# A graph network on one core: the edge table in two halves, records blanked on ScalarE, and the order of the first loads

## The chip, the cores and the metric

The kernel runs on one core of a Trainium2 chip. The metric is the device time of one execution in microseconds (us). Runs are compared by their medians.

## What is computed

Four layers work on a graph of 3125 nodes with 128 features each and 103,125 edges; edges are sorted by destination. Cut to what matters:

```python
src, dst = edge lists (50,000 random edges, both ways, and one loop per node), sorted by dst
x = layernorm(x + L0(x))   # agg = segment_sum(x[src], dst); relu((x + agg) @ W1 + b1) @ W2 + b2 + x @ Wres + bres
x = layernorm(x + L1(x))   # twice: h + mean over incoming edges, then two linear maps and relu
x = layernorm(x + L2(x))   # four times: x += 0.1 * tanh(x @ A.T + bias + sum of norm[e] * (x @ Wphi.T)[src[e]])
x = layernorm(x + L3(x))   # relu(segment_sum((x @ W + b)[src] + edge_attr @ We + be, dst))
```

The program doesn't rely on the input's shape of graph: a flag word is made during the setup (weights too large, edges not sorted by destination, too many edges at one node, and so on), and if any flag is set every engine takes a slow general path in place of the fast one. With these inputs the fast path runs.

## The kernel before

The 3125 nodes stand as 125 rows of 25 columns: node number = 25 * row + column, and each of the 25 columns ("chunks") holds 125 nodes. For each chunk the kernel builds dense matrices of 125 x 3125 edge counts and edge weights, out of one-hot vectors that TensorE multiplies (lines 1710 to 1720). These matrices go to DRAM and are read back in every later layer. So the program has a **setup**, which makes for every node a record of its up to 64 incoming edges, a **build** of the 25 pairs of matrices, and **seven rounds** of matrix products with them.

This case is about the setup, the first 56 us or so. Its steps, with the lines of the kernel before:

- **SyncE (SP)** issues the direct transfers in program order: first destinations of blocks (L412), edge pairs (L414) and edge weights (L415); then it waits for the converted table and stores it to DRAM as `edge_table` (L417); then it waits for the window gather and loads the two copies of the destination list for the order check, `here` and `after` (L421, 403 KB each), the node features x (L424, 1400 and 162.5 KB), and 20 loads of weights and biases (L427 to L438).
- **VectorE (DVE)** finds the window of the destination list in which each row's edges begin, converts edge pairs and weights into the table rows (L672, L673), searches the first edge of every node (L686 to L693, four searches of 8 chunks), runs the order check (L696 to L698: subtract, minimum, compare), blanks four record arrays (L705, L706), and then works the gathered records in six batches (`records`, L719 to L730), of 3, 3, 5, 5, 5 and 4 chunks. Between the batches stand the folding of weights (L743 to L751, which needs all weight loads), the lower halves of x (`x_lower`, L735), and a flag's check. At the end it copies the mode word (L781), which every engine waits for, and the build begins.
- **GpSimd (POOL)** issues 25 indirect gathers, one per chunk (L573). The gather of a chunk reads for each of 125 nodes the 64 table rows (768 B) from its first edge. The gathers start when the table's store has landed and the first search is done.
- **ScalarE (ACT)** has parts of every batch (`record_hi`, L1152 and L1155; `record_w1`, L1161), the squares of x for a flag (L1168), the upper halves of x (L1181), and the copies of the transposed records out of PSUM (L1197, L1200).
- **TensorE (PE)** transposes the records with an identity matrix (`record_rows`, L1401), beginning when three batches are done.

A batch i on VectorE waits for its gathers (`sd_in[i]`), for `record_hi(i)` and then for `record_w1(i)` of ScalarE. Semaphores order everything by hand; no scheduler moves an instruction.

Of the kernel before, what the change touches and what calls it, by code (L numbers as in the profile page):

```python
# [23 lines left out]
F16 = mybir.dt.float16  # L24
# [56 lines left out]
TILES = EP // 128  # L81
ORDERED = -(-EDGES // 128)
# [20 lines left out]
def build_program(nc, x, edge_pairs, edge_w, dst_blocks, edge_feats, w, out):  # L103

    ctx = ExitStack()
    with ctx:
# [3 lines left out]
        def sem(name):  # L110
            return ctx.enter_context(nc.semaphore(name))
# [65 lines left out]
        def at(off, parts, shape, dt=F32):  # L177
            size = 4 if dt in (F32, I32, U32) else 2
            n = 1
            for s in shape:  # L180
                n *= s
            assert off % 4 == 0 and off + n * size <= ARENA, (off, shape)
            v = arena[0:parts, off // 4:off // 4 + -(-n * size // 4)]
            if dt != F32:
                v = v.bitcast(dt)[:, 0:n]
            names = "abcde"[:len(shape)]
            if len(shape) > 1:
                v = v.rearrange(f"p ({' '.join(names)}) -> p {' '.join(names)}",
                                **{names[i]: shape[i] for i in range(1, len(shape))})
            return v  # L190
# [18 lines left out]
        rec = [at(o, NP, [2 * NC + 1, SLOTS], F16) for o in (6400, 12928, 40000, 46528)]  # L209
# [97 lines left out]
        table_in = sem("table_in")  # L307
# [103 lines left out]
        def _(sp):  # L411
            sp.dma_start(blk_first, dst_blocks[:, 0:1].rearrange("(p a) o -> p (a o)", a=BT4),  # L412
                         allow_slow_non_contiguous=True).then_inc(first_in, 16)
            sp.dma_start(t_pairs, edge_pairs.rearrange("(p t) c -> p t c", t=TILES)).then_inc(table_in, 16)  # L414
            sp.dma_start(t_w, edge_w.rearrange("(p t) -> p t", t=TILES)).then_inc(table_in, 16)  # L415
            sp.wait_ge(table_ok, 1)
            sp.dma_start(table.rearrange("(p t) c -> p t c", t=TILES), t_rows).then_inc(table_out, 16)  # L417
            sp.wait_ge(win_in, 16)
# [3 lines left out]
            rows = x.rearrange("(p c) f -> p c f", c=NC)  # L422
            for a, z in ((0, 112), (112, NP)):
                sp.dma_start(Xn[a:z, :, :], rows[a:z]).then_inc(x_in, 16)  # L424

            for k, t in Wn.items():
                sp.dma_start(t[:, :], w[k]).then_inc(w_in, 16)  # L427
            for i, k in enumerate(RAW):
                sp.dma_start(raw_w[:, i, :], w[k]).then_inc(w_in, 16)
# [110 lines left out]
        def _(pool):  # L540
# [28 lines left out]
            pool.wait_ge(table_out, 16)  # L569
# [78 lines left out]
        def _(dve):  # L648
# [22 lines left out]
            dve.wait_ge(table_in, 32)  # L671
            v.tensor_scalar(t_rows[:, :, 0:2], t_pairs, -float(MID), None, ALU.add)  # L672
            v.tensor_copy(t_rows[:, :, 2], t_w).then_inc(table_ok, 1)  # L673
# [21 lines left out]
            dve.wait_ge(order_in, 32)  # L695
            link(v.tensor_tensor(after, after, here, ALU.subtract))  # L696
            link(v.tensor_reduce(flags[:, 0:1], after, AX, ALU.min))
            link(v.tensor_scalar(flags[:, 0:1], flags[:, 0:1], 0.0, None, ALU.is_lt))  # L698
# [3 lines left out]
            dve.wait_ge(table_out, 16)  # L702
# [36 lines left out]
            records(1)  # L739
            records(2)  # L740
# [404 lines left out]
        def _(act):  # L1145
# [26 lines left out]
            record_w1(0)  # L1172
            act.wait_ge(x_in, 32)
            x_square(0)
            x_square(1)
            record_hi(1)
            record_w1(1)
            record_hi(2)
            x_square(2)
# [189 lines left out]
        def _(pe):  # L1369
# [36 lines left out]
            pe.wait_ge(ident_ok, 1)  # L1406
            for b in range(4):
                record_rows(b)
# [444 lines left out]
```

## Time and profile before

| | us |
|---|---|
| median of 3 runs (lowest, highest) | 1078.72 (1075.72, 1081.35) |
| the profiled execution, its own time | 1076.68 |
| its span from the first to the last instruction | 1074.9 |
| TensorE busy in the span | 1002.1 |
| mode word ready, setup ends | about 54.4 |

Times in the rows below are counted from the first instruction of the profiled execution. A row of the timeline names its start, its length, engine, line, operation, output and input, and in brackets the idle time of that engine just before it with what ended it. An instruction's length includes its start-up, so that two in a row may overlap on paper. The execution's own time is 1.8 us more than its span.

### The profile page before, as it was taken

The page shows a single profiled execution, that of the slowest core. Times are in us where ns is not written, and L with a number is a line of the kernel's source. Part 1 is how long each engine was busy: PE and PEld are TensorE (multiplying, and loading weights), DVE is VectorE, ACT ScalarE, POOL GpSimd, SP SyncE. Part 2 cuts the span into 40 slices and gives each one's busy share as a digit, 9 for nine tenths or more (in the row PEclk, how much of TensorE's full clock was granted, in tenths as well). Part 3 has the DMA queues.
Part 4 walks back from the last instruction along what each step waited for, and adds up shares of the span by engine and source line. Part 5 has one row for each costly group of instructions (what it writes and reads, how often), then busy time and mean ns, then how long its engine had stood idle before and what let it go on. Part 6 is the DMA issues. An engine that isn't in the chain of part 4 may idle for free.

```text
span 1074.9 us, 24651 instructions
## 1 busy us (share of the span) xinstructions
PE 1002.1 (93%) x10246; PEld 596.3 (55%) x10246; DVE 521.0 (48%) x1025; ACT 275.7 (26%) x561; POOL 90.0 (8%) x108
## 2 busy tenths in 40 slices
PE   0479999999999999999999999999999999999997
PEld 0367777777546556444465444564445644447454
DVE  7899999975422344211242332242233434345434
ACT  0889999995200000100000000000000001112100
POOL 4610000002131200000000000000000000000100
PEclk9999999999999999999999999999999999999999
DMA  8338778879898847887669786598765997745951
GB/s 254 83 100 342 322 323 345 328 323 375 259 363 338 319 183 287 334 330 265 233 244 418 284 312 244 194 409 335 299 243 207 355 387 267 300 154 210 417 207 34
DMA packets 60044, 301.61 MB, mean 281 GB/s; under 512 B 10634, under 2 KB 14620, under 8 KB 56413
## 3 DMA queue, kind: packets, MB, share of 16 engines
q1 hardware_dynamic: 56650, 291.26, 70.7%
q0 software_dynamic: 3344, 9.67, 2.8%
q8 instruction: 32, 0.52, 0.2%
q14 instruction: 18, 0.15, 0.0%
HBM read 238.05 MB, written 62.87 MB: 280 GB/s over the span
## 4 chain that ended last, share of the span: by engine, by line
PE 87%; DVE 3%; issue 3%; ACT 3%; POOL 1%; DMA 1%; ACTq 0%; DVEq 0%; SPq 0%
PE ps L1598 49%; PE ps L1591 19%; PE ps L1693 6%; PE ps L1720 6%; PE ps L1510 2%; PE ps L1554 2%; PE ps L1541 2%; POOL arena L573 1%; ACT arena L1272 1%; ACT arena L1271 1%; DVE arena L805 1%; DMA edge_table<-arena 1%; DMA arena<-in_edge_w 0%; PE ps L1449 0%; DVE arena L801 0%
## 5 line engine op out<-in xcount | busy, mean ns | idle before, releaser
L1598 PE MATMUL ps<-arena 125*128 125x500 f32 (+2 forms) x700 | 267.8, 537 | 0.0
L1598 PE MATMUL ps<-arena,parts_even 125*128 125x500 f32 (+2 forms) x700 | 267.5, 537 | 0.0
L1598 PEld LDWEIGHTS ps<-arena,parts_even 125*128 125x128 f32 x700 | 130.5, 188 | 125.8 <-issue 111.3
L1598 PEld LDWEIGHTS ps<-arena 125*128 125x128 f32 x700 | 130.3, 188 | 124.9 <-issue 110.4
L965 DVE TENSOR_TENSOR arena<-ps,arena 128x500 f32<-128x500 f32 (+2 forms) x28 | 17.4, 623 | 296.9 <-PE ps L1598 296.9
L1356 ACT ACTIVATE arena<-arena,bcol 128x500 f32<-128x500 f32 (+2 forms) x28 | 18.7, 667 | 482.4 <-DVE arena L968 482.4
L1591 PE MATMUL ps<-arena 125*128 125x500 f16 (+3 forms) x700 | 137.7, 352 | 1.0 <-DVE arena L965 0.9
L1271 ACT ACTIVATE arena<-ps 128x450 f16<-128x450 f32 (+1 forms) x187 | 116.2, 621 | 9.9 <-PE ps L1720 9.9
L1720 PE MATMUL ps<-arena 64*128 64x52 f16 (+1 forms) x6300 | 97.3, 176 | 18.5 <-ACT arena L1272 14.4
L801 DVE TENSOR_TENSOR arena<-arena 128x5376 f16<-128x5376 f16 (+1 forms) x38 | 110.8, 2914 | 0.0
L1272 ACT ACTIVATE arena<-ps 128x450 f32<-128x450 f32 (+1 forms) x187 | 109.5, 586 | 0.0
L1720 PEld LDWEIGHTS ps<-arena 64*128 64x128 f16 x6300 | 86.8, 93 | 35.9 <-ACT arena L1272 17.6
L1591 PEld LDWEIGHTS ps<-arena 125*128 125x128 f16 (+1 forms) x700 | 66.9, 96 | 66.9 <-issue 1.4
L1693 PE MATMUL ps<-arena,parts_even 125*128 x630 | 78.9, 270 | 0.9 <-issue 0.9
L613 POOL DMA_INDIRECT arena<-in_edge_feats,ptr x25 | 23.7, 948 | 660.4 <-DVE S L1026 472.6
L1591 PE MATMUL ps<-arena,parts_even 125*128 125x500 f16 (+3 forms) x350 | 69.3, 352 | 0.0
L1693 PEld LDWEIGHTS ps<-arena,parts_even 125*128 125x128 f16 x630 | 55.6, 96 | 8.9 <-issue 1.2
L1361 ACT ACTIVATE std<-mv,eps_col 125x4 f32<-125x4 f32 (+2 forms) x21 | 6.2, 297 | 194.3 <-DVE mv L817 194.3
L1591 PEld LDWEIGHTS ps<-arena,parts_even 125*128 125x128 f16 (+1 forms) x350 | 33.5, 96 | 31.7 <-issue 0.5
L805 DVE TENSOR_TENSOR arena<-arena 128x2184 f16<-128x2184 f16 (+1 forms) x38 | 48.4, 1273 | 0.0
L1401 PE MATMUL ps<-ident,arena 125*128 125x63 f16 x200 | 9.1, 219 | 32.8 <-DVEq L731 32.8
L880 DVE TENSOR_TENSOR arena<-ps,brow 125x512 f32<-125x512 f32 (+2 forms) x14 | 8.9, 634 | 46.3 <-PE ps L1510 46.3
(190 smaller groups left out, 731.9 us busy)
## 6 DMA issues: line engine op xcount, KB each, us to landing
arena<-weight_mats SPq DMA_DIRECT2D x20, 3250.0 KB, 11.6
arena<-weight_mats SPq DMA_DIRECT2D x20, 3000.0 KB, 10.1
arena<-count_mats SPq DMA_DIRECT2D x15, 3125.0 KB, 17.6
weight_mats<-arena SPq DMA_DIRECT2D x25, 1562.5 KB, 8.0
count_mats<-arena SPq DMA_DIRECT2D x25, 781.2 KB, 3.9
arena<-weight_mats SPq DMA_DIRECT2D x4, 2437.5 KB, 8.7
arena<-weight_mats SPq DMA_DIRECT2D x4, 2250.0 KB, 8.2
arena<-count_mats SPq DMA_DIRECT2D x3, 2343.8 KB, 13.0
```

The costliest lines, as they stand in the source:

```text
L613: nc.gpsimd.indirect_dma_start(attrs[c % 3].rearrange("p s t -> p (s t)"), None, feats_v, bass.IndirectOffsetOnAxis(ptr8[:, c:c + 1], 1)). ...
L801: v.tensor_tensor(hot_hi[u][:, e, :].rearrange("p t (a j) -> p t a j", j=2), numbers(iota_hi, n, 128), code(hi_c[:, bass.ds(q, 1), t0:t0 + ...
L805: v.tensor_tensor(hot_lo[u][:, 1:3, e, :].rearrange("p k t m -> p t k m"), eq.unsqueeze(2).to_broadcast([128, n, 2, LO]), both.unsqueeze(2 ...
L1271: s.activation(halves(stg_c), sums_of(u, 0), ACT.Copy).then_inc(counts_out, 1)
L1272: s.activation(halves(stg_w), sums_of(u, 1), ACT.Copy).then_inc(weights_out, 1)
L1510: ins = t.matmul(o, a, b[:, :], start=(i == 0 and not (general and r == 7)), stop=(i == len(terms) - 1), skip_group_check=(general and r = ...
L1541: t.matmul(ps[:, 4 + q % 2, 0:z - a], WT["L2_W"][:, :], XT[:, a:z], start=True, stop=True).then_inc(s2_done, 1)
L1554: ins = t.matmul(ps[0:NP, 2 + q % 2, c * D:c * D + D], XT[:, k:k + NP], WT["L2_Wphi"][:, :], start=True, stop=True)
L1591: ins = t.matmul(o, lhs, rhs, start=(not loop and k == 0 and j == 0), stop=(not loop and k == NC - 1 and j == 1))
L1598: ins = t.matmul(o, xs[:, k, :], rhs, start=(k == 0), stop=(k == NC - 1))
L1693: ins = t.matmul(o, parts_even[:, j, k, :], counts[:, :, k, :], start=(k == 0 and j == 0), stop=(k == NC - 1 and j == 1), skip_group_check ...
L1720: ins = t.matmul(ps[:, bank + j, o + (LO if a else 0):o + 2 * LO], hot_hi[step][rows, e, :], hot_lo[step][rows, a:z, e, :], start=(T == UN ...
```

## The change

- The edge pairs, edge weights and the table's store are cut into two halves of 405 columns. SyncE issues four loads; VectorE converts the first half when its two loads have landed, and then the second; each half is stored by itself. Whoever needs the table waits for both stores.
- Six weight loads (`RAW`) are issued right behind the stores. The loads of x, then those of the order check, and behind them the rest of the weights and biases, wait for the first batch of gathers (`sd_in[0]`). The wait on the window gather is gone.
- The blanking of the record arrays' even rows goes from VectorE (four memsets) to ScalarE (four activations with scale 0, behind both table stores). TensorE waits for them. VectorE keeps four small memsets.
- The order check on VectorE stands behind the second batch of records. On ScalarE the second batch comes ahead of the squares of x, and the third square ahead of the third batch.

```diff
-            sp.dma_start(t_pairs, edge_pairs.rearrange("(p t) c -> p t c", t=TILES)).then_inc(table_in, 16)
-            sp.dma_start(t_w, edge_w.rearrange("(p t) -> p t", t=TILES)).then_inc(table_in, 16)
-            sp.wait_ge(table_ok, 1)
-            sp.dma_start(table.rearrange("(p t) c -> p t c", t=TILES), t_rows).then_inc(table_out, 16)
-            sp.wait_ge(win_in, 16)
+            for i in range(2):
+                ts = slice(HALF[i], HALF[i + 1])
+                sp.dma_start(t_pairs[:, ts], edge_pairs.rearrange("(p t) c -> p t c", t=TILES)[:, ts]).then_inc(table_in[i], 16)
+                sp.dma_start(t_w[:, ts], edge_w.rearrange("(p t) -> p t", t=TILES)[:, ts]).then_inc(table_in[i], 16)
+            for i in range(2):
+                ts = slice(HALF[i], HALF[i + 1])
+                sp.wait_ge(table_ok, i + 1)
+                sp.dma_start(table.rearrange("(p t) c -> p t c", t=TILES)[:, ts], t_rows[:, ts]).then_inc(table_out, 16)
+            for i, k in enumerate(RAW):
+                sp.dma_start(raw_w[:, i, :], w[k]).then_inc(w_in, 16)
+            sp.wait_ge(sd_in[0], 16 * REC_AT[1])
...
-            dve.wait_ge(table_in, 32)
-            v.tensor_scalar(t_rows[:, :, 0:2], t_pairs, -float(MID), None, ALU.add)
-            v.tensor_copy(t_rows[:, :, 2], t_w).then_inc(table_ok, 1)
+            for i in range(2):
+                ts = slice(HALF[i], HALF[i + 1])
+                dve.wait_ge(table_in[i], 32)
+                v.tensor_scalar(t_rows[:, ts, 0:2], t_pairs[:, ts], -float(MID), None, ALU.add)
+                v.tensor_copy(t_rows[:, ts, 2], t_w[:, ts]).then_inc(table_ok, 1)
...
-                v.memset(r_[:, 0:2 * NC, :].rearrange("p (c z) s -> p c z s", z=2)[:, :, 0, :], 0.0)
                 v.memset(r_[:, 2 * NC, :], 0.0)
...
+            act.wait_ge(consts, 1)
+            act.wait_ge(table_out, 32)
+            for o in REC_OFF:
+                s.activation(at(o, NP, [2 * NC + 1, SLOTS // 2])[:, 0:2 * NC, :].rearrange("p (c z) s -> p c z s", z=2)[:, :, 0, :],
+                             self_hi[:, :].unsqueeze(2).to_broadcast([NP, NC, SLOTS // 2]), ACT.Copy, scale=0.0).then_inc(rec_blank, 1)
...
             pe.wait_ge(ident_ok, 1)
+            pe.wait_ge(rec_blank, len(rec))
```

How the moves stand on the engines. On SyncE, the transfers behind the edge loads; before, from the table's store on (`in_dst_blocks 128x806` are the order check's two loads, `in_x` is x, `in_L_...` are weights):

```order
L417 DMA edge_table<-arena 128x2430
L421 DMA arena<-in_dst_blocks 128x806 x2
L424 DMA x_buf<-in_x 112x3200
L424 DMA x_buf<-in_x 13x3200
L427 DMA sb_L_W<-in_L_W 128x128 x2
```

and now, where the wait for the first batch of gathers stands ahead of the first row with `in_x`:

```order
L424 DMA edge_table<-arena 128x1215 x2
L426 DMA arena<-in_L_W1a 128x128
L426 DMA arena<-in_L_W2a 128x128
L426 DMA arena<-in_L_W1b 128x128
L426 DMA arena<-in_L_W2b 128x128
L426 DMA arena<-in_L_W 128x128
L426 DMA arena<-in_L_Wphi 128x128
L430 DMA x_buf<-in_x 112x3200
L430 DMA x_buf<-in_x 13x3200
L433 DMA arena<-in_dst_blocks 128x806 x2
L435 DMA sb_L_W<-in_L_W 128x128 x2
```

Six weight loads moved ahead, x and the order check's loads changed places, and all of them moved behind a wait. On VectorE, before, between the last search and the first batch of records:

```order
L696 TENSOR_TENSOR arena<-arena 128x806
L697 TENSOR_REDUCE flags<-arena 128x1
L698 TENSOR_SCALAR flags<-flags 128x1
L699 TENSOR_TENSOR flags<-arena,dval 125x1
L703 MEMSET arena 128x1
L705 MEMSET arena 125x25x32
```

and now, from the last row of the second batch to the first of the third (it is `in_dst_blocks` that L744 waits for):

```order
L733 TENSOR_TENSOR arena<-arena 125x3x63
L744 TENSOR_TENSOR arena<-arena 128x806
L745 TENSOR_REDUCE flags<-arena 128x1
L746 TENSOR_SCALAR flags<-flags 128x1
L722 TENSOR_TENSOR arena<-arena,dmid 125x320
```

The three instructions of the check moved from a place ahead of all batches to one between the second and the third. On ScalarE, now, the start of its program (L1167 blanks the records, L1181 squares x):

```order
L1167 ACT_TABLE_LOAD
L1167 ACTIVATE arena<-self_hi 125x25x32 x4
L1159 ACTIVATE arena<-arena,magic_col 125x189
L1162 ACTIVATE arena<-arena,magic_col 125x3x63
L1174 ACTIVATE arena<-arena 125x3x63
L1159 ACTIVATE arena<-arena,magic_col 125x189
L1162 ACTIVATE arena<-arena,magic_col 125x3x63
L1174 ACTIVATE arena<-arena 125x3x63
L1181 ACTIVATE arena,x_squares<-x_buf 125x896 x3
L1159 ACTIVATE arena<-arena,magic_col 125x315
```

The blanking came in ahead of the first batch, the load of the function table moved behind the same waits with it, and the three squares stand together behind the second batch.

## Rows read from the trace of the kernel before

**Rows 1.** Page, part 1: busy time by engine.

```profile
PE 1002.1 (93%) x10246; PEld 596.3 (55%) x10246; DVE 521.0 (48%) x1025; ACT 275.7 (26%) x561; POOL 90.0 (8%) x108
```

**Rows 2.** Stretch 14.57 to 25.74: busy by engine, TensorE's clock, DMA share, GB/s.

```profile
14.57:25.74 11.17, 0.00 (x0) 0.00 (x0) 10.37 (x30) 0.00 (x0) 8.47 (x9) 1.00 1.07 261
```

**Rows 3.** Timeline of VectorE, 0 to 56 us.

```profile
7.25 1.01 DVE L672 TENSOR_SCALAR arena<-arena 128x1620 f32<-128x1620 int32 x1 [1.98 <-DMA arena<-in_edge_w]
...
10.56 0.81 DVE L686 CAST arena<-arena 128x1280 f32<-128x1280 int32 x1
...
13.38 0.16 DVE L693 TENSOR_SCALAR ptr<-ptrf 128x8 int32<-128x8 f32 x1
...
19.54 0.99 DVE L696 TENSOR_TENSOR arena<-arena 128x806 int32<-128x806 int32 x1
...
21.77 0.16 DVE L699 TENSOR_TENSOR flags<-arena,dval 125x1 f32<-125x1 f32 x1
...
25.74 0.41 DVE L719 TENSOR_TENSOR arena<-arena,dmid 125x192 f32<-125x192 f32 x1
...
29.19 0.40 DVE L719 TENSOR_TENSOR arena<-arena,dmid 125x192 f32<-125x192 f32 x1 [0.97 <-DMA arena<-edge_table,ptr]
...
31.80 0.58 DVE L719 TENSOR_TENSOR arena<-arena,dmid 125x320 f32<-125x320 f32 x1
...
34.84 0.48 DVE L730 TENSOR_TENSOR arena<-arena 125x315 f16<-125x315 f32 x1
...
37.48 0.57 DVE L719 TENSOR_TENSOR arena<-arena,dmid 125x320 f32<-125x320 f32 x1
...
41.63 0.49 DVE L730 TENSOR_TENSOR arena<-arena 125x315 f16<-125x315 f32 x1 [1.00 <-ACT arena L1161]
...
50.82 0.48 DVE L719 TENSOR_TENSOR arena<-arena,dmid 125x256 f32<-125x256 f32 x1
```

**Rows 4.** Timeline of SyncE's queue, 0 to 56 us.

```profile
8.89 0.33 SPq L417 DMA_DIRECT2D edge_table<-arena  x1
9.96 1.62 SPq L421 DMA_DIRECT2D arena<-in_dst_blocks  x2
11.62 1.13 SPq L424 DMA_DIRECT2D x_buf<-in_x  x2
...
27.38 0.25 SPq L438 DMA_DIRECT2D be_row<-in_L_be  x1
```

**Rows 5.** Timeline of GpSimd, 0 to 56 us.

```profile
14.83 0.95 POOL L573 DMA_INDIRECT arena<-edge_table,ptr  x1 [8.16 <-DMA edge_table<-arena]
...
17.33 0.95 POOL L573 DMA_INDIRECT arena<-edge_table,ptr  x1 [0.30 <-issue]
...
21.65 0.95 POOL L573 DMA_INDIRECT arena<-edge_table,ptr  x1 [0.30 <-issue]
...
47.92 1.03 POOL L573 DMA_INDIRECT arena<-edge_table,ptr  x1 [0.30 <-issue]
```

**Rows 6.** Timeline of ScalarE, 0 to 56 us.

```profile
0.75 1.28 ACT L1152 ACT_TABLE_LOAD   x1 [0.75 <-PEq L1845]
25.74 0.54 ACT L1152 ACTIVATE arena<-arena,magic_col 125x189 f32<-125x189 f32 x1 [23.71 <-DMA arena<-edge_table,ptr]
...
26.93 0.93 ACT L1168 ACTIVATE arena<-x_buf 125x896 f16<-125x896 f32 x1
...
34.27 2.85 ACT L1181 ACTIVATE parts_even<-x_buf 125x3200 f16<-125x3200 f32 x1
...
39.26 0.99 ACT L1200 ACTIVATE arena<-ps 128x1008 f16<-128x1008 f32 x1
...
50.60 0.63 ACT L1152 ACTIVATE arena<-arena,magic_col 125x252 f32<-125x252 f32 x1 [0.66 <-DMA arena<-edge_table,ptr]
```

**Rows 7.** DMA queues, 16 to 20 us: packets, MB, share; q0 has no row.

```profile
q1 hardware_dynamic: 91, 1.15, 105.3%
```

**Rows 8.** DMA queues, 20 to 22 us.

```profile
q0 software_dynamic: 42, 0.11, 25.1%
```

More of the change, by code:

```diff
@@ L81 @@
 TILES = EP // 128
+HALF = (0, TILES // 2, TILES)
 ORDERED = -(-EDGES // 128)
@@ L208, in build_program @@
         w_slots = at(0, NP, [NC, SLOTS])
-        rec = [at(o, NP, [2 * NC + 1, SLOTS], F16) for o in (6400, 12928, 40000, 46528)]
+        REC_OFF = (6400, 12928, 40000, 46528)
+        rec = [at(o, NP, [2 * NC + 1, SLOTS], F16) for o in REC_OFF]
         hiR, loR, w1R, w2R = (r_[:, 1:, :].rearrange("p (c z) s -> p c z s", z=2)[:, :, 0, :] for r_ in rec)
@@ L306, in build_program @@
         before_ok = sem("before_ok")
-        table_in = sem("table_in")
+        table_in = [sem(f"table_in{i}") for i in range(2)]
+        rec_blank = sem("rec_blank")
         table_ok = sem("table_ok")
@@ L413, in _ @@
                          allow_slow_non_contiguous=True).then_inc(first_in, 16)
-            sp.dma_start(t_pairs, edge_pairs.rearrange("(p t) c -> p t c", t=TILES)).then_inc(table_in, 16)
-            sp.dma_start(t_w, edge_w.rearrange("(p t) -> p t", t=TILES)).then_inc(table_in, 16)
-            sp.wait_ge(table_ok, 1)
-            sp.dma_start(table.rearrange("(p t) c -> p t c", t=TILES), t_rows).then_inc(table_out, 16)
-            sp.wait_ge(win_in, 16)
+            for i in range(2):
[9 more added lines that the diff above has]
+            sp.wait_ge(sd_in[0], 16 * REC_AT[1])
+            rows = x.rearrange("(p c) f -> p c f", c=NC)
+            for a, z in ((0, 112), (112, NP)):
+                sp.dma_start(Xn[a:z, :, :], rows[a:z]).then_inc(x_in, 16)
             flat = dst_blocks.rearrange("a b -> (a b)")
@@ L568, in _ @@
             table_v = table.rearrange("(a b) t -> a (b t)", b=SLOTS)
-            pool.wait_ge(table_out, 16)
+            pool.wait_ge(table_out, 32)
             for c in range(NC):
@@ L693, in _ @@
                 v.tensor_scalar(ptr8[:, cs], ptrf[:, cs], float(FE), None, ALU.mult).then_inc(ptr_ok, 1)
[L695 to L698, printed above, removed]
             v.tensor_tensor(flags[0:NP, 5:6], win[0:NP, WIN - 1:WIN], dval[0:NP, NC:NC + 1], ALU.is_lt)
             last = SLOTS - 1
-            dve.wait_ge(table_out, 16)
+            dve.wait_ge(table_out, 32)
             v.memset(code_base, -1.0)
             for r_ in rec:
-                v.memset(r_[:, 0:2 * NC, :].rearrange("p (c z) s -> p c z s", z=2)[:, :, 0, :], 0.0)
                 v.memset(r_[:, 2 * NC, :], 0.0)
@@ L739, in _ @@
             records(1)
+            dve.wait_ge(order_in, 32)
+            link(v.tensor_tensor(after, after, here, ALU.subtract))
+            link(v.tensor_reduce(flags[:, 0:1], after, AX, ALU.min))
+            link(v.tensor_scalar(flags[:, 0:1], flags[:, 0:1], 0.0, None, ALU.is_lt))
             records(2)
@@ L1172, in _ @@
             record_w1(0)
+            record_hi(1)
+            record_w1(1)
             act.wait_ge(x_in, 32)
@@ L1175, in _ @@
             x_square(1)
-            record_hi(1)
-            record_w1(1)
+            x_square(2)
             record_hi(2)
-            x_square(2)
             record_w1(2)
```

5 lines of the change are left out of this document (removed).

## The prediction

> **What bounds the kernel now.** I read the page first: TensorE is busy for 1002.1 of 1074.9 us [rows 1], so the long rounds are full and the change, which touches the setup alone, can give only what the setup gives. In the setup TensorE waits; between 14.57 and 25.74 us it runs nothing while VectorE is busy for 10.37 of 11.17 us [rows 2]. Then I followed the setup's engines along their timelines. There are two chains that end nearly together. The first is GpSimd's: 25 gathers, the first at 14.83 when the table's store has landed (it waited 8.16 us for that), the last issued from 47.92 to 48.95 [rows 5], and its data seen by ScalarE at 50.60 [rows 6]. The second is VectorE's: it works batch after batch and takes up the sixth batch at 50.82 [rows 3]. So at the sixth batch, behind which stands the mode word that all engines wait for, VectorE comes 0.2 us after the data. An earlier gather stream alone gives 0.2 us; VectorE has to come earlier too. VectorE's chain from 25.74 on has two waits: 0.97 us for the second batch's data, and 1.00 us in the fourth batch, at 41.63, for ScalarE's `record_w1` [rows 3]. ScalarE gets there late since it starts the 2.85 us of upper halves (L1181) only at 34.27 [rows 6], behind its part of the third batch.
>
> **The sum is made** against the profiled execution, 1076.68 us. Whatever moves the mode word moves the end by as much, since everything behind it waits for it.
>
> **Step 1, the table in halves.** The edge loads have landed at about 7.23, when VectorE begins; it converts until the store is issued at 8.89 [rows 3, 4], so 1.6 us. With the first half done while the second is landing, some 0.8 us of this stays behind the second landing, so 0.8 us is saved. The store took from 8.89 until the gathers began at 14.83, 5.9 us at most [rows 4, 5], and the loads for the order check and x were issued on top of it from 9.96 on [rows 4], which now they aren't. Lower bound for what is left of it: half, 2.95 us; upper bound: all of it. From 8.1 on that puts its landing between 11.0 and 14.0. But the gathers need the first search as well, ready at 13.54, after a cast that began at 10.56 [rows 3], as soon as VectorE came to it; the window it casts had landed at 9.96, when SyncE's wait for it ended [rows 4]. VectorE now comes 0.8 us earlier, at 9.8, while the window's gather now shares the engines with the first half's store and may land up to 1 us later. So the search is ready between 12.9 and 13.9, and the first gather starts there too, not at 14.83: 0.9 to 1.9 us earlier. I take 13.5, that is 1.3 us earlier, in the middle, since both bounds are about as far. With the same 25 issues the last data come at about 49.3.
>
> **Step 2, the first batch and what was cleared from its way.** Before, the third gather was issued by 18.28 and its data came at 25.74, 7.5 us later [rows 5, 6]: from 16 to 20 us the queue of the direct loads held the 16 engines and the gathers' queue moved no packet, and from 20 to 22 it had a quarter [rows 7, 8]. For the last batch, with no loads beside it, the same way took 1.65 us (48.95 to 50.60) [rows 5, 6]. Now x waits for the first batch, so it lands at about 16.95 + 1.65 = 18.6, 7 us earlier. VectorE saves the order check ahead of it, 2.2 us (19.54 to 21.77), and with the four memsets most of the 4.0 us from there to 25.74 [rows 3], and is ready at about 20. So the first batch, 2.5 us, lies between 20 and 22.5 instead of at 25.74. ScalarE had been idle for 23.71 us ahead of its first batch [rows 6]; a table load of 1.28 us and four activations of 800 columns at 0.83 each, from the 0.93 for 896 columns [rows 6], 4.6 us in all, go from 13.5 to 18.1 and hide there. If ScalarE were late by up to 1 us, the first batch would still be done long before the second's data. All of this costs nothing, but it also gains nothing by itself: the second batch decides.
>
> **Step 3, the second batch.** Its last gather was issued by 22.60 [rows 5], now 21.3. Bounds for its data: 23 with free engines, 29.2 as before. SyncE issues x at 18.7, and with 1.6 MB at the 261 GB/s of the busy stretch [rows 2] it fills the engines from about 19.4 to 25.5, in which the gathers' queue stands still as in [rows 7]. Then the two gathers share with the order check's loads. I take 27.5, nearer to the late bound, because these rows show the same neighbours. VectorE works the second batch in 2.5 us, until 30.0.
>
> **Step 4, the order check in its new place.** Its loads, 0.83 MB, are queued behind x, and all gathers of the while go beside them, about 0.6 MB: 3.0 MB from 19.4 at 261 GB/s ends at 30.9, at 300 GB/s at 29.4. I take 30.4. VectorE, which executes in order, waits there, and the third batch is queued behind it; the check takes 2.2 us, so the third batch begins at 32.6 instead of 31.80 [rows 3], and with its 3.5 us (31.80 to 35.32) ends at 36.1: **0.8 us later than before**. On TensorE the transposes of the records wait for this; ScalarE took the first of them only at 39.26 [rows 6], 3.9 us behind the batch, so there is room for 0.8 us.
>
> **Step 5, what absorbs it.** Behind the third batch VectorE needs 2.2 us for the weights' folding, which waits for all weight loads. SyncE took 16.0 us from x (11.62) to the end of its last issue (27.63) [rows 4]; less six loads moved ahead at 0.57 each (1.13 for two [rows 4]), plus 1.6 for the order check's two, and from 18.7 on, that ends at 32.9, landed by about 35, just under 36.1. The fourth batch then reaches its wait for ScalarE 0.8 us later, at 41.4 instead of 40.6, and ScalarE is there at 41.6 if it starts the 2.85 us of L1181 at 34.27 as before. It does nearly that: the third batch's product is done by VectorE at about 33.8, and ScalarE has by then done its part of the second batch (1.2 us, as from 25.74 to 26.93 [rows 6]) and three squares of about 1 us, so 31.7, and `record_hi(2)`, some 1.3 us for five chunks; `record_w1(2)` ends at about 34.2. So the wait shrinks from 1.00 to 0.2 us and VectorE goes on at 41.63 as before. It reaches the sixth batch at 50.8 as before, now 1.5 us after its data.
>
> **The sum:** +0.8 for the order check on VectorE's chain, -0.8 in the wait for ScalarE, and the 1.3 us that the gathers gain end in a wait for VectorE: **0.0 us**, bounds -1.3 (all steps at the good end) and +2.2 (below). That is 1076.7 in the profiled execution. The median of the runs shown is 2.0 above that execution, and its lowest run 1.0 below it; the forecast for a median stands between, 1077.5.
>
> **Rivals.**
>
> The gain comes through: the second batch lands by 26, so its work ends by 28.5, the order loads have landed by 29, and the third batch's data, 1.3 us earlier, decide. Then ScalarE and VectorE are both 1.3 us earlier down to the sixth batch (49.5), where the data (49.3) are just in time: -1.3 us, 1075.4, or 1076.2 as a median. For it speaks that the gathers did get a share as soon as the load of x thinned out [rows 8]; against it [rows 7]. The Trainium skill bears on this: DMA: Bandwidth & Descriptors, section Queues, rings and completion order, says that each engine takes turns between its queues, packet by packet. By that the gathers would not stand still beside x, and this rival would be the forecast; the trace shows no packet of theirs up to 20 us, though the third of them had been issued by 18.28 [rows 5, 7].
>
> It gets slower, through the order check: if its loads land at 32.9 and not at 30.4, VectorE waits 2.4 us longer there with four batches queued behind. The stretch's mean of 261 GB/s already includes the gathers, but more of them may come (0.77 MB instead of 0.6), and the landing lies behind the last packet, by up to the 1.65 us of a gather's whole way; with 1.2 of it, 19.4 + 12.3 + 1.2 = 32.9. From a landing at about 30.6 on, the 1.00 us of the old wait is used up and every microsecond is one of the kernel: +2.2 us, 1078.9, or 1079.7 as a median. The weights, 2 us behind, would come late together with it. For it speaks that the loads that started at 9.96 now start at 18.7, nearly 9 us later, while VectorE's need comes only 2 us later.
>
> The halves don't do what they are for: the gathers still start at 14.8, since window, loads and stores run on the same engines. Then the second batch lands as in step 3 or 1 us later, and the end is where the sum has it or 0.5 later, 1077.2. The Trainium skill speaks for this one: DMA: Bandwidth & Descriptors, section Rules for kernel authors, advises against cutting one transfer into two that share the 16 engines. It weighs a transfer alone; here VectorE's 0.8 us lie between the halves.
>
> **How the numbers follow.** Chances: no net change 0.45, the gain 0.25, the late order check 0.25, halves without effect 0.05. All of them lie within 0.25% of the time before, while the three runs before spread over 5.6 us, 0.5%. A difference under 0.5% (5.4 us) is about what a measurement of this kernel can't tell from no change. For faster by over that, the gain and a scatter of four more microseconds would have to come together: 0.03. For slower by over that, the order check's loads or the weights would have to be 3 us later than in the rival, with the scatter: 0.04. Range for the median: from the lowest run less the gain and a little (1074) to the highest run plus a part of the rival's 2.2 (1082).
>
> **What the profile after would show.** Step 1: first gather between 12.9 and 13.9. Step 2: the first batch on VectorE at about 20, ScalarE's blanking over before it. Step 3: second batch at 27 to 28. Step 4: VectorE's subtraction (L744) with an idle time ahead of it that ends with a transfer of the destination list. Step 5: the wait for ScalarE in the fourth batch gone or under 0.3 us, the sixth batch at 50.8 with its data there since 49.3. The forecast is wrong if the sixth batch begins before 50 or after 51.8, or if a gather that runs longer than the usual 0.95 us moves the data behind VectorE.

## The result: slower by 0.43%

| | before | after |
|---|---|---|
| median of 8 runs, us (lowest, highest) | 1079.05 (1075.72, 1081.83) | 1083.36 (1079.39, 1084.78) |
| profiled execution, us | 1076.68 | 1084.31 |
| its span, us | 1074.9 | 1082.5 |
| mode word written, us from the span's start | 54.27 | 58.51 |

The ratio of the medians is 1.0043, with a 95% interval of 1.0026 to 1.006. That is within the 0.5% which the prediction set as hard to tell from no change, but the interval lies clear of 1. The forecast was no net change, and the median after is 1.4 us above its range. The setup ends 4.24 us later, and the medians differ by 4.3 us. Of the 7.6 us between the two spans, the other 3.4 us lie in the build, in a wait of TensorE and a lower clock behind it, which the kernel before shows too in its second profile (e7, last section).

VectorE's timeline of the kernel after (start us, us, engine, line, operation, out<-in, count, the idle time before it and what ended it) is the counterpart of [rows 3]; L719 is now L722, L730 is L733, L693 is L701, and the check's L696 is L744:

```profile
7.83 1.00 DVE L680 TENSOR_SCALAR arena<-arena 128x810 f32<-128x810 int32 x1 [0.71 <-DMA arena<-in_edge_w]
...
11.09 0.83 DVE L694 CAST arena<-arena 128x1280 f32<-128x1280 int32 x1 [0.16 <-DMA arena<-in_dst_blocks,win_ati]
...
13.93 0.16 DVE L701 TENSOR_SCALAR ptr<-ptrf 128x8 int32<-128x8 f32 x1
...
20.53 0.47 DVE L722 TENSOR_TENSOR arena<-arena,dmid 125x192 f32<-125x192 f32 x1
...
31.20 0.41 DVE L722 TENSOR_TENSOR arena<-arena,dmid 125x192 f32<-125x192 f32 x1 [8.13 <-DMA arena<-edge_table,ptr]
...
34.96 1.00 DVE L744 TENSOR_TENSOR arena<-arena 128x806 int32<-128x806 int32 x1 [1.28 <-DMA arena<-in_dst_blocks]
...
37.21 0.57 DVE L722 TENSOR_TENSOR arena<-arena,dmid 125x320 f32<-125x320 f32 x1
...
45.94 0.48 DVE L733 TENSOR_TENSOR arena<-arena 125x315 f16<-125x315 f32 x1
...
55.07 0.49 DVE L722 TENSOR_TENSOR arena<-arena,dmid 125x256 f32<-125x256 f32 x1
...
58.51 0.15 DVE L788 CAST mode<-ps 1x1 int32<-1x1 f32 x1
```

The first batch comes at 20.5 as forecast, 5.2 us earlier. Then VectorE stands idle for 8.13 us, until the second batch's data come at 31.20 (before 29.19), and for another 1.28 us, until the order check's loads come at 34.96. The third batch begins at 37.21, 5.4 us later than before. Of these 5.4 us, 2.0 are the second batch's later data (31.20 against 29.19), 2.25 are the check's work (34.96 to 37.21), and the rest, 1.2, is the wait for its loads. In the fourth batch (45.94) the wait for ScalarE is gone. The sixth batch begins at 55.07, 4.25 us later. GpSimd's timeline, the counterpart of [rows 5]:

```profile
14.88 0.95 POOL L579 DMA_INDIRECT arena<-edge_table,ptr  x1 [7.99 <-DMA edge_table<-arena]
...
17.38 0.95 POOL L579 DMA_INDIRECT arena<-edge_table,ptr  x1 [0.30 <-issue]
...
21.13 1.12 POOL L579 DMA_INDIRECT arena<-edge_table,ptr  x1 [0.30 <-issue]
```

ScalarE's timeline, the counterpart of [rows 6]:

```profile
15.52 3.14 ACT L1167 ACTIVATE arena<-self_hi 125x800 f32<-125x800 f32 x4
19.98 0.55 ACT L1159 ACTIVATE arena<-arena,magic_col 125x189 f32<-125x189 f32 x1 [1.32 <-DMA arena<-edge_table,ptr]
...
53.93 0.66 ACT L1159 ACTIVATE arena<-arena,magic_col 125x252 f32<-125x252 f32 x1
```

The gathers begin at 14.88, as late as before (14.83). ScalarE's blanking takes 3.14 us and is over at 18.7, ahead of the first data at 19.98. The last data no longer bind: ScalarE takes the sixth batch's at 53.93 without an idle time, long after the last gather. SyncE's queue, the counterpart of [rows 4]:

```profile
19.98 0.79 SPq L430 DMA_DIRECT2D x_buf<-in_x  x2
20.81 0.83 SPq L433 DMA_DIRECT2D arena<-in_dst_blocks  x2
```

x is issued when the first batch has landed, at 19.98, the check's loads at 20.81. The DMA queues in the time behind that (packets, MB, share of 16 engines), from 21 to 25 us:

```profile
q1 hardware_dynamic: 85, 1.09, 101.4%
```

and from 25 to 26 us, in the same view:

```profile
q1 hardware_dynamic: 16, 0.20, 82.6%
q0 software_dynamic: 9, 0.04, 16.8%
```

From 21 to 25 us the gathers' queue has no row: no packet of a gather moves for these 4 us of x, as in [rows 7]; when x thins out, a few do. And in the chain of waits (start us, us, link) the check's loads are a link of 13.74 us, from their issue to their landing:

```profile
21.20 13.74 DMA arena<-in_dst_blocks
```

All that moved from the first row of x until then, from 20.9 to 34.94 us (all queues, then each):

```profile
DMA packets 1879, 3.73 MB, mean 265 GB/s; under 512 B 298, under 2 KB 1364, under 8 KB 1753
q1 hardware_dynamic: 1487, 2.91, 80.2%
q0 software_dynamic: 391, 0.81, 22.3%
```

### The profile page after: what moved, and what is told of

Its sections match the earlier page's. It is cut to its first block, busy times and chain, and to the rows that moved or that the text cites. A ratio compares the mean times of both kernels' runs of the same rounds, so it can differ in the third digit from the quotient of the medians.

```text
span 1082.5 us, 24659 instructions
## 1 busy us (share of the span) xinstructions
PE 1005.7 (93%) x10246; PEld 598.7 (55%) x10246; DVE 519.2 (48%) x1023; ACT 279.0 (26%) x565; POOL 90.7 (8%) x108
## 4 chain that ended last, share of the span: by engine, by line
PE 87%; DVE 4%; ACT 3%; issue 3%; DMA 2%; SPq 0%; ACTq 0%; POOL 0%; DVEq 0%
PE ps L1612 49%; PE ps L1605 19%; PE ps L1707 7%; PE ps L1734 6%; PE ps L1524 2%; PE ps L1568 2%; PE ps L1555 2%; DMA arena<-in_dst_blocks 1%; ACT arena L1285 1%; ACT arena L1284 1%; DMA edge_table<-arena 0%; PE ps L1463 0%; DMA arena<-in_edge_w 0%; DVE arena L808 0%; PE ps L1580 0%
## 5 line engine op out<-in xcount | busy, mean ns | idle before, releaser
L1369 ACT ACTIVATE arena<-arena,bcol 128x500 f32<-128x500 f32 (+2 forms) x28 | 18.7, 667 | 482.4 <-DVE arena L975 482.4
L1734 PE MATMUL ps<-arena 64*128 64x52 f16 (+1 forms) x6300 | 98.0, 177 | 18.1 <-ACT arena L1285 14.3
L1568 PEld LDWEIGHTS ps<-sbT_L_Wphi,XT 128*125 128x125 f32 x200 | 26.0, 187 | 9.2 <-issue 7.9
```

What stands on the lines that cost most here:

```text
L1568: ins = t.matmul(ps[0:NP, 2 + q % 2, c * D:c * D + D], XT[:, k:k + NP], WT["L2_Wphi"][:, :], start=True, stop=True)
L1734: ins = t.matmul(ps[:, bank + j, o + (LO if a else 0):o + 2 * LO], hot_hi[step][rows, e, :], hot_lo[step][rows, a:z, e, :], start=(T == UN ...
```

## The experiments

The sum that is compared is the time of the mode word, since the changes act ahead of it. Three profiles of the kernel before, or with its setup, put it at 54.06, 54.27 and 55.20 (e10, the first profile, e7), so a difference under a microsecond between two single profiles says little. Kernels timed in several rounds have a ratio with an interval.

**The check and its loads earlier** (e1). The changed kernel with this edit on SyncE and VectorE:

```diff
             for i, k in enumerate(RAW): ...
+            for i, t in enumerate((here, after)): ...   # the check's loads, no wait
             sp.wait_ge(sd_in[0], 16 * REC_AT[1])
...
-            for i, t in enumerate((here, after)): ...
...
             records(0)
+            dve.wait_ge(order_in, 32) ...               # the check
             records(1)
-            dve.wait_ge(order_in, 32) ...
             records(2)
```

> The changed kernel, with the order check's two loads issued right behind the six early weight loads (no wait for gathers) and the check on VectorE between the first and the second batch, where VectorE stood idle for 8.1 us. x and the other weights still wait for the first gathers. Theory A (the check and its late loads sit on VectorE's chain: 1.28 us of waiting plus 2.2 us of work, and x with the check's loads in front of the second batch's data): second batch before 29.5, mode word at 54.3 to 55.2 instead of 58.51, so 3.3 to 4.2 us less than the changed kernel, ratio to before 0.999 to 1.001. Theory B (it is x alone, issued behind the first gathers, that holds up the second batch): second batch still at about 31, third at 33.7, mode word at 55.5 to 56.5, 1.2 to 2.2 us slower than before.

Its VectorE timeline:

```profile
31.02 0.41 DVE L722 TENSOR_TENSOR arena<-arena,dmid 125x192 f32<-125x192 f32 x1 [5.39 <-DMA arena<-edge_table,ptr]
...
35.33 0.58 DVE L722 TENSOR_TENSOR arena<-arena,dmid 125x320 f32<-125x320 f32 x1 [1.84 <-DMA arena<-edge_table,ptr]
...
56.62 0.15 DVE L788 CAST mode<-ps 1x1 int32<-1x1 f32 x1
```

The mode word comes at 56.62, 1.9 us earlier than in the changed kernel; the ratio to before is 1.0029 (1.0011 to 1.0047). Theory B holds: with no load of the check behind x, the second batch's data still come at 31.02, after 5.39 us of idling. The third batch then waits 1.84 us for its own data, a cost that neither theory had.

**The direct loads in the old order** (e2), and without the wait for the first gathers. Everything else of the change stays; the edit, shortened to the order of the loads:

```diff
-            for i, k in enumerate(RAW): ...
-            sp.wait_ge(sd_in[0], 16 * REC_AT[1])
-            x; order check; Wn
+            sp.wait_ge(win_in, 16)
+            order check; x; Wn; RAW
```

> The changed kernel with the direct loads back in the old order and without the wait for the first gathers (the check's loads, x, then all weights); halves, blanking on ScalarE and the check's place behind the second batch stay. Theory A: the check no longer waits for its loads, but its 2.2 us stay on VectorE's chain behind the second batch: first batch near 25.7 and second near 29.2 as before, third at 33.9 instead of 31.8, less the 1.0 us that VectorE waited for ScalarE in the fourth batch: mode word at 55.3 to 55.7, some 1.2 us slower than before and 3 us faster than the changed kernel. Theory B: the place of the check costs nothing once the loads are early: mode word at 54.3 as before.

Its VectorE timeline:

```profile
29.46 0.40 DVE L722 TENSOR_TENSOR arena<-arena,dmid 125x192 f32<-125x192 f32 x1 [0.57 <-DMA arena<-edge_table,ptr]
...
32.08 1.00 DVE L744 TENSOR_TENSOR arena<-arena 128x806 int32<-128x806 int32 x1
...
34.33 0.58 DVE L722 TENSOR_TENSOR arena<-arena,dmid 125x320 f32<-125x320 f32 x1
...
55.63 0.15 DVE L788 CAST mode<-ps 1x1 int32<-1x1 f32 x1
```

The numbers of this run's theory A hold: second batch at 29.46 as before, no wait ahead of the check (32.08), third batch at 34.33, mode word at 55.63. The ratio is 1.0011 (0.9996 to 1.0026). So of 4.2 us the order of the loads and their wait for the first gathers make 2.9 (58.51 to 55.63). What is left, 1.4 us against 54.27, fits the check's 2.25 us of work on VectorE's chain less the 1.00 us of waiting for ScalarE that is gone; the halves are in it too, and the scatter is nearly as large.

**Halves alone** (e3), the kernel before with only the halves' three places of the diff, cut at 405; and the same **cut at 404** (e6), `HALF = (0, 404, TILES)`:

> The kernel before with the table in two halves of 405 columns alone. If the halves do what they are for: gathers begin at 13.5, mode word at 54.1 (VectorE is 0.2 us behind the data). If they don't (the changed kernel began its gathers at 14.88, before 14.83): gathers at 14.8 to 15.3, each conversion of a half as long as that of the whole (1.00 us), mode word at 54.3 to 54.9.

> The kernel before with the table in halves of 404 and 406 columns instead of 405 and 405. If the odd number of columns is why VectorE converts half a table as slowly as a whole one (1.00 us against 1.01): each half takes about 0.52 us and the second store is issued about 0.5 us earlier than with 405. If not: 1.00 us each.

VectorE's timeline of e3:

```profile
5.73 1.00 DVE L679 TENSOR_SCALAR arena<-arena 128x810 f32<-128x810 int32 x1 [0.34 <-DMA arena<-in_edge_w]
...
8.06 1.00 DVE L679 TENSOR_SCALAR arena<-arena 128x810 f32<-128x810 int32 x1 [0.99 <-DMA arena<-in_edge_w]
...
15.26 0.16 DVE L700 TENSOR_SCALAR ptr<-ptrf 128x8 int32<-128x8 f32 x1
```

its GpSimd timeline:

```profile
16.20 0.95 POOL L578 DMA_INDIRECT arena<-edge_table,ptr  x1 [9.40 <-DVE ptr L700]
```

and VectorE's timeline of e6:

```profile
5.66 0.59 DVE L679 TENSOR_SCALAR arena<-arena 128x808 f32<-128x808 int32 x1 [0.30 <-DMA arena<-in_edge_w]
...
7.99 0.58 DVE L679 TENSOR_SCALAR arena<-arena 128x812 f32<-128x812 int32 x1 [1.39 <-DMA arena<-in_edge_w]
8.48 0.43 DVE L680 COPY arena<-arena 128x406 f32<-128x406 f32 x1
```

Cut at 405, each half takes VectorE 1.00 us, as long as the whole table (1.01); cut at 404, 0.59 and 0.58. So it is the odd number of columns that makes half the table as dear as the whole. But even with the even cut the second half's conversion ends at 8.91 (8.48 + 0.43), no earlier than the whole table's in the kernel before, whose store was issued at 8.89 [rows 4]: the second half's data come at 7.99 and not at 7.2; its two loads are issued behind two more. And the gathers begin later than before, at 16.20 and 15.63, where they wait for the search and not for the store: VectorE had idled 1.25 and 1.17 us ahead of the search's cast for the window's gather, which it never does in the profiles with the table whole. In all six profiles with halves the gathers begin between 14.64 and 16.33, in the eight with the whole table between 14.18 and 14.98. The mode word comes at 55.88 and 55.35.

**The table whole** (e5), the changed kernel with one load of pairs and weights, one conversion and one store:

> The changed kernel with the edge table whole again (one load of pairs, one of weights, one conversion, one store); everything else of the change stays. If the halves are neutral: gathers begin at 14.3 to 14.9 and the mode word comes at 58.0 to 58.6. If the halves cost time (two conversions of 1.00 us each where the whole took 1.01, and the second half's loads at 7.8 instead of 7.2): store issued at 8.9, landed without the check's loads beside it at 13.3 to 13.9, gathers at 13.6 to 14.2, mode word at 57.2 to 57.8.

Its VectorE timeline:

```profile
57.99 0.14 DVE L782 CAST mode<-ps 1x1 int32<-1x1 f32 x1
```

The gathers begin at 14.26, 0.6 us earlier than with halves, and the mode word comes 0.5 us earlier. The halves cost about that, within the scatter; the rest of the delay stays as it was (VectorE waits 1.23 us for the check's loads, until 34.46).

**x in four pieces** (e4), the changed kernel with rows of 3 KB instead of 12.5 KB:

```diff
-            for a, z in ((0, 112), (112, NP)):
-                sp.dma_start(Xn[a:z, :, :], rows[a:z]).then_inc(x_in, 16)
+            for c0, c1 in ((0, 6), (6, 12), (12, 18), (18, NC)):
+                for a, z in ((0, 112), (112, NP)):
+                    sp.dma_start(Xn[a:z, c0:c1, :], rows[a:z, c0:c1]).then_inc(x_in, 16)
```

The waits for x follow it, with 128 in place of 32.

> The changed kernel with x loaded in four pieces of 6, 6, 6 and 7 columns (rows of 3 KB instead of 12.5 KB), eight issues instead of two. If the long rows of x are why the gathers' queue stands still beside it: packets of the gathers between 21 and 25 us, second batch at 28 or earlier, but the check's loads later by the 6 issues (up to 3 us). If any direct load ahead in the queue does it, whatever its rows: no packets of the gathers while x moves, second batch at 31 as in the changed kernel or later; mode word at 58.5 or later.

Its DMA queues from 23 to 28 us, in which x moves:

```profile
q1 hardware_dynamic: 456, 1.17, 85.0%
q0 software_dynamic: 96, 0.20, 15.3%
```

and its VectorE timeline:

```profile
28.70 0.41 DVE L723 TENSOR_TENSOR arena<-arena,dmid 125x192 f32<-125x192 f32 x1 [4.18 <-DMA arena<-edge_table,ptr]
...
34.91 1.00 DVE L745 TENSOR_TENSOR arena<-arena 128x806 int32<-128x806 int32 x1 [3.73 <-DMA arena<-in_dst_blocks]
...
58.43 0.15 DVE L789 CAST mode<-ps 1x1 int32<-1x1 f32 x1
```

Now 96 packets of the gathers move beside x, and the second batch comes at 28.70, 2.5 us earlier than in the changed kernel, though the gathers had begun 1.45 us later. This run cuts x into eight transfers instead of two, and not only into shorter rows. That the number of transfers isn't the reason is seen in the changed kernel itself: from 28 to 31 us, when x is through and the check's loads move, two transfers with rows of 3.2 KB, its queues show

```profile
q1 hardware_dynamic: 170, 0.47, 60.9%
q0 software_dynamic: 125, 0.25, 34.5%
```

So it is beside the long rows that the gathers' queue stands still. The mode word comes at 58.43 all the same: the check's loads, behind x in the queue, land at 34.91 as before, and VectorE now waits 3.73 us for them. What is won at the second batch is lost one place further.

**The kernel before again** (e7) and the kernel before with **the blanking alone on ScalarE** (e12):

> The kernel before once more, to see how far one profile of the setup lies from another. If the setup repeats: first gather at 14.6 to 15.0, batches within 0.5 us of the first profile's, mode word at 54.0 to 54.6. If landings scatter by more than a microsecond: mode word anywhere from 53.5 to 56, and differences of a microsecond between the kernels above mean nothing.

> The kernel before with the blanking of the records on ScalarE alone. If, as the prediction had it, the memsets on VectorE lay in time in which it waited for the first batch's data anyway: VectorE idle ahead of the first batch for 2 to 4 us, first batch at 25.3 to 27, mode word at 54.0 to 55.4, within the scatter of the three profiles that have the setup of the kernel before (54.06, 54.27, 55.20). If it matters: mode word outside that.

VectorE's timeline of e7:

```profile
55.20 0.14 DVE L781 CAST mode<-ps 1x1 int32<-1x1 f32 x1
```

and of e12:

```profile
25.49 0.40 DVE L720 TENSOR_TENSOR arena<-arena,dmid 125x192 f32<-125x192 f32 x1 [2.74 <-DMA arena<-edge_table,ptr]
...
53.81 0.14 DVE L782 CAST mode<-ps 1x1 int32<-1x1 f32 x1
```

The setup of the kernel before repeats within 0.9 us (54.27 and 55.20), and not within the 54.0 to 54.6 of the first expectation. With the blanking on ScalarE, VectorE is idle for 2.74 us ahead of its first batch: the memsets lay in a wait for data. The mode word, at 53.81, is just below the three profiles before, by less than they scatter; no cost is seen.

**Versions that share the engines** (e8, e9): table whole, blanking on ScalarE; SyncE waits until the table has landed, then issues the check's loads, x in four pieces and the weights, waiting for no gather. In e8 the check stands between the first and second batch, in e9 ahead of the first, and ScalarE squares x between the first and second batch again.

> A version built on what the first four runs showed: table whole; SyncE waits until the table has landed in DRAM and then issues the check's loads, x in four pieces with rows of 3 KB (which let the gathers' packets through), and the weights, without waiting for gathers; check on VectorE between the first and the second batch; records blanked on ScalarE. If the rows' length and the collision with the store are what counts: gathers from 13.6 to 14.0, first batch by 22.5, second by 26.5, third by 31, last data by 49.6, mode word at 52.8 to 53.6, that is 0.7 to 1.5 us less than the kernel before, ratio 0.9985 to 0.9995. If any direct load beside the gathers holds them up as long as before: second batch at 29, third at 32, mode word at 54 to 55 and a ratio of 1.000 to 1.001.

> The version before this (table whole; the check's loads, x in pieces of 3 KB rows and the weights issued when the table has landed, no wait for gathers; blanking on ScalarE), with the order check back ahead of the first batch on VectorE and ScalarE's squares of x back between its first and its second batch. If the chain on VectorE is the bound: no check on it and no wait for ScalarE at the third batch, so third batch at 31 to 31.8, sixth batch at 50 to 50.8, mode word at 53.5 to 54.3, against 54.27 and 55.20 in the two profiles of the kernel before and 55.15 with the check between the batches; ratio 0.998 to 1.000. If the data are: third batch at 33 with an idle time that ends with a gather, mode word at 55.

VectorE's timeline of e8:

```profile
35.33 0.58 DVE L725 SCALAR_TENSOR_TENSOR arena<-arena 125x315 f32<-125x315 f16 x1 [0.81 <-ACT arena L1157]
...
55.15 0.15 DVE L783 CAST mode<-ps 1x1 int32<-1x1 f32 x1
```

and of e9:

```profile
32.61 0.58 DVE L721 TENSOR_TENSOR arena<-arena,dmid 125x320 f32<-125x320 f32 x1 [0.94 <-DMA arena<-edge_table,ptr]
...
54.68 0.14 DVE L783 CAST mode<-ps 1x1 int32<-1x1 f32 x1
```

e8 has a ratio of 1.001 (0.9996 to 1.0023) and its mode word at 55.15, later than either expectation: the first batch's data come at 24.91 and not by 22.5, and the second batch, behind the check, makes ScalarE late for the third (0.81 us at 35.33). e9 has 0.9987 (0.9969 to 1.0004), mode word at 54.68; VectorE waits for the third batch's data until 32.61, near the second case of its expectation. The gathers begin 0.6 us earlier in both (14.2 to 14.3), but nothing of it arrives at the mode word that a profile could tell from scatter.

**The first weight store of the build in pieces** (e10, on the kernel before), and **both together** (e11, with e9):

```diff
-                sp.dma_start(weight_mats[0, 1], ...).then_inc(mats_out[0], 16)
+                for a, z in ((0, 1042), (1042, 2084), (2084, NC * NP)):
+                    sp.dma_start(weight_mats[0, 1][:, a:z], ...[:, a:z]).then_inc(mats_out[0], 16)
```

> The kernel before, with the first store of a weight matrix in the build (rows of 12.5 KB, issued about 16 us behind the mode word) in three pieces with rows of 4.2 KB; nothing else. The profiles show TensorE waiting some 6 us behind that store's issue for nothing that the trace names, 0.9 us long in two profiles and 3.0 to 3.5 us in seven, and one packet of 16 KB of instructions that lands at its end. If that wait is TensorE's code, held up beside long rows as the gathers are beside x: wait under 1 us, and the times leave the upper of their two groups (about 1080) for the lower one (about 1076), median 1076 to 1077, ratio 0.996 to 0.998. If the wait has another cause: median as before, two groups as before.

> The second sharing version (mode word at 54.68, ratio 0.9987) and the first weight store in three pieces (TensorE's wait 2.25 us, ratio 0.9987) together. If both gains are real and separate they add: ratio 0.9965 to 0.998, mode word at 53.5 to 54.7, wait 0.9 to 2.3 us. If each was scatter: ratio 0.999 to 1.001.

TensorE's timeline of e10 has this row behind that store:

```profile
76.92 0.28 PE L1694 MATMUL ps<-arena,parts_even 125*128 x1 [2.25 <-issue]
```

and that of e11:

```profile
77.35 0.58 PE L1703 MATMUL ps<-arena,parts_even 125*128 x2 [2.45 <-issue]
```

The wait is 2.25 and 2.45 us, between the two lengths seen elsewhere (eight profiles of that time had the long one, not the seven that the expectation names). e10 has a ratio of 0.9987 (0.9971 to 1.0002), and its times spread as widely (1073.1 to 1080.8) as those of the kernel before beside it (1074.7 to 1080.9); e11 has 0.9997 (0.9982 to 1.0012), with the mode word at 54.39. The gains didn't add; no version was shown to be faster than the kernel before.

## Why the prediction was wrong, step by step

- **The bound** was read rightly: what moves the mode word moves the end, and VectorE's chain ends the setup. That 4.24 us there and 4.3 us in the medians agree so closely is in part luck: the mode word of the kernel before scatters by 1.1 us, and the ratio's interval spans 2.8 to 6.5 us.
- **Step 1 failed.** "I take 13.5": the gathers began at 14.88. Two terms missed. The first is that "the first gather starts there too", where the search is ready. In e3, where the search is what releases it, the first gather starts at 16.20 and the search's last row ends at 15.42, 0.78 us earlier; the same 0.78 us stand in every profile that names the search as releaser (e1, e2, e3, e6, e8, e9 and e11), and the step put them at nothing. In the changed kernel the search ends at 14.09 and the gather starts 0.79 us behind it, so the search fits as its bound, though the profile names the store. In the kernel before it was 1.29 us, so there it was the store. The second is that the window's cast would begin 0.8 us earlier, at 9.8; it began at 11.09. "Some 0.8 us of this stays behind the second landing" had taken that landing to be at 7.23 as before. It came at 7.83, behind two more issues, and the odd 405 columns took 1.00 us, not half of 1.01, so the second half was converted at 9.17 and not at 8.1. The price of the halves is small, about 0.5 us (e5), within the scatter. The third rival, "The halves don't do what they are for", came true beside the second, with a chance of 0.05. The Trainium skill (DMA: Bandwidth & Descriptors, section Rules for kernel authors) advises against two transfers to disjoint halves of the partitions, since both use the same 16 engines. The halves here are cut by columns, and what came out, 14.88 against 14.83, is in line with it.
- **Step 2 held.** The first batch's way from issue to data was 18.33 to 19.98, 1.65 us as taken from the last batch of before (the landing itself came 1.4 us after the 18.6 of the forecast, by step 1), and VectorE had it at 20.5. The blanking and the memsets cost nothing that shows (e12).
- **Step 3 failed, by 3.7 us.** "I take 27.5", with 29.2 "as before" for the late bound; it was 31.20. The mechanism was named, that the gathers' queue stands still beside x, but its times were too short: x moved from 20.9, not 19.4 (step 1's delay for the most part), its long rows took until about 27.5, 6.6 us and not 6.1, and the second batch's data came 3.7 us behind that, not 2.0. The late bound was wrong, since x now stood in front of the second batch instead of the first. The check's loads behind x are not the reason: without them the data came at 31.02 (e1).
- **Step 4 failed, by 4.6 us.** The check's loads were put at 30.4 and came at 34.96; the third batch was 5.4 us late, not 0.8. The rate was right, 265 GB/s against 261. What was mis-sized is the amount, 3.73 MB against 3.0, which is 2.8 us at that rate: the gathers took 0.81 MB and not 0.6, and the direct queue 2.91 MB where x and the check's loads make 2.4. The other half megabyte is weights, issued behind the check's loads, which the sum left out. Most of the rest is the start, 20.9 and not 19.4. Step 3's miss alone would have turned the sign too: with the check's loads on time, the second batch's work ends at 33.7 and the check's 2.25 us later the third begins at about 36, still 4 us late.
- **Step 5 held** in its mechanism: VectorE took up 1.00 us where it had waited for ScalarE, the weights were in time (VectorE went into them without a wait, at 40.88), and 5.4 us at the third batch became 4.25 at the sixth.
- **The rival that came true** is the second, "It gets slower, through the order check". It had 0.25 and a price of 2.2 us; it cost 4.2. Its landing of the check's loads, 32.9, was 2.1 us too early. And it had the second batch in time, which it wasn't: with the check out of the way and its loads early, 1.9 of the 4.2 us come back (e1), with the old order and no wait for the gathers 2.9 (e2).
- The range, 1074 to 1082, left out the median by 1.4 us, since the rival's bounds stopped at 2.2 us. The 0.04 stood for slower by over 0.5%, which 0.43% is not. Two sums of the prediction are off by 0.1 us by their own numbers (search ready from 12.8, not 12.9; the rival +2.3, not +2.2), which changes nothing.

## What to carry to other kernels

A load that is put behind a wait doesn't only come later; it also comes in front of whatever is issued next, and where its rows are long (12.5 KB here) the short rows of another queue may not move beside it at all. So before big loads are delayed to clear the way for a first batch, ask what the second batch then stands behind, and whether the loads can be cut into shorter rows. When a landing is put from a rate, count all that moves until then, also what is issued later. A check moved from a time in which its engine would wait anyway into the chain costs its whole length (2.25 us here) and any wait for its loads (1.28 us), less a wait further down that it fills (1.00 us).

## What was not expected of the hardware

**Rows of a transfer decide whether another queue moves beside it.** Beside rows of 12.5 KB no packet of the gathers moved for 4 us; beside rows of 3 KB 96 packets moved in 5 us (e4), and beside rows of 3.2 KB 125 packets in 3 us (the changed kernel, 28 to 31 us). The Trainium skill has each DMA engine take turns between its queues packet by packet (DMA: Bandwidth & Descriptors, section Queues, rings and completion order); the traces agree with it for the short rows alone.

**VectorE's conversion of 32-bit integers** took 1.00 us for 128 x 405 pairs and 0.58 for 406, 1.01 for 810 (e3, e6 and [rows 3]). The Trainium skill says that the mode with two read ports wants the outermost dimension even, or odd and the same in source and destination (VectorE: DVE Perf Modes, section Mode 2×_2P). The even counts (404, 406 and 810) agree with it; whether 405 pairs count as the same on both sides, where the destination alone has gaps, no run here shows.

**A wait of TensorE in the build whose cause the trace doesn't name** differs from profile to profile. It comes behind the first store of count and weight matrices, and has two lengths: 0.9 us (the kernel before in its first profile, and e2), or 3.0 to 3.5 us (the changed kernel and nine others); e10 and e11 lie between. Behind the mode word the span goes on for 1020.2 and 1020.6 us in the two profiles with the short wait, and for 1022.3 to 1024.9 in the ten with the long one. TensorE's timeline of the changed kernel there:

```profile
82.01 0.58 PE L1707 MATMUL ps<-arena,parts_even 125*128 x2 [3.00 <-issue]
```

and its time windows behind the wait (stretch, length, then busy time and count of TensorE's matmuls and weight loads, VectorE, ScalarE, GpSimd, granted clock, DMA share, GB/s):

```profile
82.50:87.30 4.80, 4.70 (x139) 3.69 (x138) 3.87 (x3) 3.52 (x8) 0.00 (x0) 0.50 0.11 42
```

After 3.00 us of idling, the granted clock is 0.50, that is 1.2 GHz, for 4.8 us; behind the short wait of the kernel before it is 1.00 (75.80 to 83 us), and behind its long wait in e7, of 3.17 us, 0.50 again (80 to 83 us). The spans differ by 7.6 us and the setup by 4.24, which leaves 3.4; 2.1 of them are the longer wait (3.00 less 0.92), and the other 1.3 are put down to the slow clock by subtraction alone. One packet of 16 KB of instructions lands while that store moves: between 73 and 74 us in the kernel before, with TensorE going on at 75.80, and between 79 and 80 in the changed kernel, with TensorE going on at 82.01. The Trainium skill says that engines refill their instructions in blocks of 16 KiB through DMA queues of their own (Runtime: NRT & Kernel Launch, section Instruction fetch mechanics). That this packet is TensorE's, held up as the gathers are, is a guess and not shown: with the store in shorter rows the wait came down to 2.25 and 2.45 us, and not to 0.9.
